# Token graph stage of a small language-model tower: the odd groups' table loads on GpSimd's queue, id rows behind the scalings, norms and weight products inside the batch loop

## The chip, the cores and the metric

One core of a Trainium2 chip runs the whole program. The metric is the device time of one execution in microseconds. The core has five engines with an instruction stream each: TensorE (PE, matmuls, with its weight loads as PEld), VectorE (DVE), ScalarE (ACT), GpSimd (POOL) and SyncE (SP, which only issues DMAs here). An engine works through its stream in order; semaphores order the engines among each other. ACTq and SPq in the profile are the streams of ScalarE and SyncE as they issue DMAs.

## What is computed

The input is 128 sequences of 128 token ids. Three stages follow one another; each adds to the stream `h`. Only the first is touched by the change:

```python
mask = si != 0; equal = si == si.transpose(0, 2, 1)
rel = equal * tril * mask * mask.transpose(0, 2, 1)       # per sequence, 128 x 128
A_in = rel / where(rel.sum(-2) == 0, 1, rel.sum(-2))
pos_index = (length - arange(T) * seq_mask) * seq_mask
pe = emb_table[pos_index]                                 # [B, T, 64]
pe = pe / maximum(sqrt(sum(pe * pe, axis=1)), 1e-12)
h = einsum('bji,bjh->bih', A_in, einsum('bth,oh->bto', pe, W_in)) + b_oah
...
h = h + relu_attention(layernorm(h))                      # causal, relu, row counts
h = h + head_attention_and_ffn(layernorm(h))              # 4 heads x 4 experts, softmax
```

## The kernel before

The sequences are worked on in 32 groups of four (`GB = 4`), in 16 pairs of an even group (u = 0) and an odd one (u = 1). The loop of the first stage, `token_graph`, has a three-step pipeline over the pairs: in round `it` an engine works on pair `it` in its first step, on `it - 1` in the next, and so on. `rounds` makes such a loop as code with a hardware loop, `rounds_out` writes all rounds out. Each engine runs its own:

- **SyncE and ScalarE**, `fetch` (L164): for group g, wait until the gather of the group three before is done (`ps_agg`), issue the load of the id rows (L171: four rows of ids, each broadcast to 128 partitions, 256 KB), and for each of the four sequences read a number from `a_row_i` into a register (L174) and issue a load of 128 table rows that starts there (L175, 32 KB). SyncE does it for the even groups, ScalarE for the odd ones. There are four buffers of each, so the loads of two pairs can be ahead.
- **VectorE**: `graph` makes the masks of pair `it` (L269, four operations a group, from `a_id_rows`, the keys and a constant); `mean` of pair `it - 1` (L277 to L282) divides the gathered sums by their counts; `store` of `it - 2` (L287) adds the bias and writes `h_all`; `statistics` of `it - 3` (L523), and after each fourth pair `moments` (L484 to L491).
- **TensorE**: `turn` of pair `it - 2` (L370, transposes of the means), `gather` of `it - 1` (L362, mask times table rows, with a column of ones for the counts), `project` of `it - 2` (L378, times `W_in`).
- **ScalarE**, behind its `fetch` of pair `it`: `turned` of pair `it - 2` (L320), the scaling of the turned means by one over their norm. Ahead of the first one it makes the inverse roots (L309, L311).

Ahead of the loop, in each engine's order, stand: on GpSimd memsets and the splitting of the counts into bits (L207 to L212); on VectorE eight shifts by these bits (L252, L254); on TensorE two transposes and six matmuls that give the sums of squares (L338 to L348), which VectorE copies and clamps (L256, L258); then the products of weights for the later stages, on TensorE `products_a` and `products_b` (L422 to L451, banks 4 to 7), on VectorE `vector_a` and `vector_b` (L432 to L463). TensorE waits for the last of them ahead of the loop. The stages are separated by barriers: the relu attention starts when all engines have left the first.

Of the kernel before, what the change touches and what calls it, by code (L numbers as in the profile page):

```python
# [20 lines left out]
ALU = mybir.AluOpType  # L21
# [3 lines left out]
B, T, H = 128, 128, 64  # L25
NH, NE, D = 4, 4, 16
GB = 4
NG = B // GB
# [95 lines left out]
def token_graph(nc, ins, M, ps, W, ln):  # L124
# [3 lines left out]
    with ctx:  # L128
# [34 lines left out]

        def fetch(eng, it, g, u, s, mine):  # L164


            if u != mine:
# [3 lines left out]
            eng.dma_start(id_rows[:, s, :, :], ins["x"][bass.ds(g * GB, GB), :].rearrange("(o b) t -> o b t", o=1)  # L171
                          .to_broadcast([128, GB, T])).then_inc(S[f"row_in{s}"], 16)
# [4 lines left out]
        with nc.Block() as block:  # L177
# [16 lines left out]
            def _(pool):  # L194
# [7 lines left out]
                for k in range(7, -1, -1):  # L202
# [5 lines left out]
                    if k:  # L208
# [3 lines left out]
                        pool.tensor_tensor(bit[:, 2, k:k + 1], bit[:, 3, k:k + 1], d, ALU.add).then_inc(S["rest"], 1)  # L212

            @block.vector
            def _(dve):
# [30 lines left out]
                for i in range(8):  # L246
                    k = 7 - i
# [7 lines left out]
                dve.wait_ge(S["ps_placed"], 1)  # L255
                dve.tensor_copy(placed_t[:].rearrange("p c b -> p (c b)"), ps[2][:, 0:2 * B]).then_inc(S["placed_t"], 1)  # L256
                dve.wait_ge(S["ps_sums"], 1)
                dve.tensor_scalar(inv[:], ps[3][:, 0:B // 2], 1e-24, None, ALU.max).then_inc(S["sums"], 1)  # L258
# [39 lines left out]
                rounds_out(NG // 2, [(0, graph), (1, mean), (2, store), (3, statistics)])  # L298

            @block.scalar  # L300
            def _(act):
# [22 lines left out]
                rounds(act, NG // 2, [(0, lambda it, g, u, s: fetch(act, it, g, u, s, 1)), (2, turned)])  # L324

            @block.tensor
            def _(pe):
# [6 lines left out]
                pe.wait_ge(S["sq0"], 2)  # L334
                pe.wait_ge(S["row"], 1)
                pe.wait_ge(S["placed"], 8)
                for c in range(2):
                    m = pe.transpose(ps[2][:, c * B:(c + 1) * B], placed[:, 0, c * T:(c + 1) * T], ident)  # L338
                m.then_inc(S["ps_placed"], 1)
                pe.wait_ge(S["placed_t"], 1)  # L340
                pe.wait_ge(S["rows2"], 1)
                pairs = row[0:1, :].rearrange("o (p k) -> o k p", k=2)
                used = placed_t[:].rearrange("j c (p k) -> j c k p", k=2)
                for k in range(2):
                    r = slice(k * H, (k + 1) * H)
                    pe.matmul(ps[3][r, 0:B // 2], sq0[0:1, r], pairs[:, k, :], start=True, stop=False)
                    pe.matmul(ps[3][r, 0:B // 2], rows2[:, 0, :], used[:, 0, k, :], start=False, stop=False)
                    m = pe.matmul(ps[3][r, 0:B // 2], rows2[:, 1, :], used[:, 1, k, :], start=False, stop=True)  # L348
                m.then_inc(S["ps_sums"], 1)
                W.products_a(pe)  # L350
                W.products_b(pe)
                pe.wait_ge(W.S["done"], 1)
# [28 lines left out]
                rounds_out(NG // 2, [(2, turn), (1, gather), (2, project)])  # L381
# [3 lines left out]
class Weights:  # L385
# [33 lines left out]
    def products_a(self, pe):  # L419
        pe.wait_ge(self.S["in"], self.loaded)  # L420
        for k in range(NH * NE):
            pe.matmul(self.ps[4][0:D, k * D:(k + 1) * D], self.wq_o[:, k, :], self.wk_o[:, k // NE, :], start=True, stop=True)  # L422
        for k in range(2):
            r = slice(k * H, (k + 1) * H)
            pe.matmul(self.ps[5][r, 0:H], self.w4[:, 0, :], self.w4[:, 1, :], start=True, stop=True)
# [1039 lines left out]
```

## Time and profile before

| | us |
|---|---|
| median of 3 runs (1035.51 to 1036.18) | 1036.1 |
| the profiled execution | 1035.35 |
| its span, first to last instruction | 1033.5 |
| TensorE busy in it | 937.5 |
| VectorE busy | 778.8 |
| ScalarE busy | 506.7 |
| GpSimd busy | 284.9 |

The profile is of one execution; its span leaves out what lies around the first and the last instruction. Times in the timeline are counted from the span's start. "Busy" leaves out the issuing of DMAs and the reading of registers, so that an engine's stream can be full while the engine counts as idle; the reader sees that in the timeline, in the lines of ACTq and SPq. The granted clock of TensorE, 1.00 at full speed, is given by stretch; over the span its mean is 0.951. The first stage takes the first 136 us of the span.

### The profile page before, as it was taken

What the parts mean: (1) busy time and instruction counts of PE and PEld (TensorE: products, weight loads), DVE (VectorE), ACT (ScalarE), POOL (GpSimd) and SP (SyncE); (2) the same over time, 40 slices, a digit from 0 to 9 for tenths busy, and PEclk for the clock granted to TensorE, in tenths of its full rate; (3) what the DMA queues carried; (4) which work ended last, traced back from release to release, by engine and by line L of the source; (5) the groups of instructions that cost most, each with busy time, mean ns of one, the idle gap of its engine ahead of it and who ended that gap; (6) DMA issues with size and microseconds to landing.
All of it is one profiled execution on the core that took longest, in us unless ns stands there. A gap on an engine that the chain in (4) does not pass through costs nothing.

```text
span 1033.5 us, 24935 instructions
## 1 busy us (share of the span) xinstructions
PE 937.5 (91%) x8968; PEld 606.7 (59%) x8968; DVE 778.8 (75%) x2259; ACT 506.7 (49%) x916; POOL 284.9 (28%) x401
## 2 busy tenths in 40 slices
PE   2877969976999999999999999999999999868885
PEld 1877959974555555555555555555555555435554
DVE  4588846676778888888888888888888887737775
ACT  0111233333556555655566556655655565426663
POOL 3000044411023223322332233223322332243443
PEclk9986589997999999999999999999999999969997
DMA  4255300000000000000000000000000000000112
GB/s 111 79 126 128 98 2 2 1 1 22 14 23 14 13 14 23 14 13 14 23 14 13 14 23 14 13 14 23 14 14 14 23 14 14 3 0 21 48 45 52
DMA packets 52853, 29.07 MB, mean 28 GB/s; under 512 B 41954, under 2 KB 44402, under 8 KB 52738
## 3 DMA queue, kind: packets, MB, share of 16 engines
q1 hardware_dynamic: 40194, 20.82, 8.2%
q10 hardware_dynamic: 12544, 6.71, 2.5%
q8 instruction: 73, 1.20, 0.5%
q14 instruction: 42, 0.34, 0.1%
HBM read 13.87 MB, written 4.19 MB: 17 GB/s over the span
## 4 chain that ended last, share of the span: by engine, by line
PE 68%; DVE 3%; issue 2%; POOL 2%; ACT 1%; SPq 0%; DMA 0%; POOLq 0%; ACTq 0%
PE bank L1054 13%; PE bank L1066 12%; PE bank L1073 11%; PE bank L1042 9%; PE bank L1028 7%; PE bank L1058 3%; PE bank L1043 3%; PE bank L1010 2%; POOL c_qk L1237 2%; PE bank L1018 2%; PE bank L1371 2%; PE bank L1385 1%; PE bank L1364 1%; DVE c_qk L1257 1%; ACT c_p L950 1%
## 5 line engine op out<-in xcount | busy, mean ns | idle before, releaser
L950 ACT ACTIVATE c_p<-bank 128x1024 f32<-128x1024 f32 x256 | 248.1, 1021 | 250.2 <-PE bank L1058 250.2
L804 DVE TENSOR_REDUCE c_nmax<-bank 128x4 f32<-128x512 f32 (+3 forms) x512 | 226.1, 484 | 56.1 <-PE bank L1043 54.1
L744 POOL TENSOR_TENSOR c_oz<-c_oz,c_gs 128x256 f32<-128x256 f32 x128 | 78.3, 645 | 485.8 <-DVE c_gs L846 485.8
L1054 PE MATMUL bank<-c_qk 32*128 32x512 f32 x1024 | 146.0, 640 | 1.1 <-DMA c_qk<-c_nmax_t 1.1
L1042 PE MATMUL bank<-c_kbd,c_qk 128*128 128x512 bf16 (+3 forms) x512 | 137.9, 309 | 2.5 <-DVE c_nmax L804 2.5
L1066 PE MATMUL bank<-c_p,c_v 128*32 128x512 f32 x1024 | 136.4, 604 | 4.0 <-ACT c_p L950 3.9
L1073 PE MATMUL bank<-w_sel,c_om 128*128 128x84 f32 x1024 | 137.4, 277 | 0.8 <-DVE c_om L813 0.8
L1073 PEld LDWEIGHTS bank<-w_sel,c_om 128*128 128x128 f32 x1024 | 124.1, 191 | 18.1 <-DVE c_om L813 1.7
L1054 PEld LDWEIGHTS bank<-c_qk 32*128 32x128 f32 x1024 | 40.0, 182 | 107.8 <-ACT c_qk L936 50.3
L813 DVE TENSOR_TENSOR c_om<-bank,c_live 128x512 f32<-128x512 f32 x128 | 88.1, 688 | 18.7 <-PE bank L1066 12.1
L1043 PE MATMUL bank<-w_tri,w_onehot 128*128 128x128 bf16 x512 | 94.7, 217 | 0.0
L936 ACT ACTIVATE c_qk<-bank,w_b_q 128x512 f32<-128x512 f32 x128 | 80.8, 684 | 27.9 <-PE bank L1028 27.8
L1042 PEld LDWEIGHTS bank<-c_kbd,c_qk 128*128 128x128 bf16 x512 | 49.6, 97 | 59.5 <-issue 30.2
L1058 PEld LDWEIGHTS bank<-w_onehot,w_low 32*128 32x128 bf16 x2048 | 43.2, 93 | 69.1 <-issue 69.1
L1028 PE MATMUL bank<-c_xt,w_q 64*128 64x256 f32 x512 | 73.5, 407 | 0.0
L825 DVE TENSOR_TENSOR c_oz<-bank,c_rs 128x320 f32<-128x320 f32 x128 | 62.9, 491 | 4.4
L320 ACT ACTIVATE a_xt<-bank,a_inv 128x128 f32<-128x128 f32 x64 | 18.3, 368 | 70.7 <-issue 49.6
L822 DVE RECIPROCAL c_rs<-bank 128x16 f32<-128x16 f32 x128 | 32.9, 257 | 25.0 <-PE bank L1073 24.2
L1058 PE MATMUL bank<-w_onehot,w_low 32*128 32x128 bf16 x2048 | 51.4, 214 | 0.0
L1028 PEld LDWEIGHTS bank<-c_xt,w_q 64*128 64x128 f32 x512 | 45.9, 190 | 8.2 <-ACT c_qk L936 0.4
L1043 PEld LDWEIGHTS bank<-w_tri,w_onehot 128*128 128x128 bf16 x512 | 50.2, 98 | 0.7
L362 PE MATMUL bank<-a_pe_rows,a_rel 128*128 128x65 f32 x256 | 44.6, 348 | 2.4 <-DVE a_rel L269 2.4
(190 smaller groups left out, 1439.4 us busy)
## 6 DMA issues: line engine op xcount, KB each, us to landing
c_kbd<-c_qk SPq DMA_DIRECT2D x128, 64.0 KB, 2.0
a_id_rows<-in_x SPq DMA_DIRECT2D x16, 256.0 KB, 3.4
a_id_rows<-in_x ACTq DMA_DIRECT2D x16, 256.0 KB, 3.6
c_qk<-c_nmax_t SPq DMA_DIRECT2D x256, 4.0 KB
out_h<-c_qk SPq DMA_DIRECT2D x16, 256.0 KB, 2.6
a_pe_rows<-in_table SPq DMA_DIRECT2D x64, 32.0 KB, 2.5
a_pe_rows<-in_table ACTq DMA_DIRECT2D x64, 32.0 KB, 2.5
cst<-in_consts SPq DMA_DIRECT2D x1, 642.0 KB, 4.6
```

The costliest lines, as they stand in the source:

```text
L744: i = pool.tensor_tensor(o, o, w.to_broadcast([T, NE, NH, D]), ALU.mult)
L804: i = dve.tensor_reduce(nmax[:, u, b // 2, :, b % 2, a], MB[(3 * b + j) % 2][:, at:at + NH * w] .rearrange("p (n w) -> p n w", n=NH), X, A ...
L813: dve.tensor_tensor(om[:, b % 2].rearrange("p e (a s) -> p a e s", a=NBLK), OB.rearrange("p (a e s) -> p a e s", a=NBLK, e=NE), live[:, q ...
L936: i = act.activation(Q[:, q].rearrange("p b (a e s) -> p e b a s", a=NBLK, e=NE)[:, e].rearrange("p (k r) a s -> p k r a s", r=2), pair(ba ...
L950: act.activation(P[:, b % 2, 2 * h:2 * h + 2, :].rearrange("p n c -> p (n c)"), banks[:, 2 * h * 512:(2 * h + 2) * 512], ACT.Exp).then_inc ...
L1028: m = pe.matmul(ps[bank + r][:, k * 2 * T:(k + 1) * 2 * T], w_q[rows, 2 * half + k, :], xt[rows, q % 2, :], start=True, stop=True)
L1042: pe.matmul(o, x[:, 1::2], k[:, :, 1::2], start=(at == 0), stop=False, skip_group_check=True)
L1043: m = pe.matmul(o[:, :, a * BLK:w], onehot[:], tri[:], start=False, stop=True, skip_group_check=True)
L1054: pe.matmul(ps[n], K[r, q, b, :], Q[r, q, b, :], start=True, stop=False, skip_group_check=True)
L1058: m = pe.matmul(ps[n][:, a * T:(a + 1) * T], low[r, a, :], onehot[r, :], start=False, stop=True, skip_group_check=True)
L1066: m = pe.matmul(OB[32 * n:32 * n + 32, :], V[:, q, b, n, :], P[:, b % 2, n, :], start=True, stop=True)
L1073: m = pe.matmul(ZB[:, e * Z_COLS:(e + 1) * Z_COLS], om[:, b % 2, e, :], sel[:, e, :], start=True, stop=True)
```

## The change

- ScalarE no longer issues table loads. GpSimd does it for the odd groups, behind its bit arithmetic, with the same waits, register reads and sizes. The id rows of the odd groups stay with ScalarE, as `odd_rows`.
- In ScalarE's round, `turned` of pair `it - 2` now comes first, and the id rows of pair `it` behind it.
- `rounds_out` takes `behind`, a table of work to put ahead of the round that follows the named one. Norms go behind round 1 on TensorE and VectorE; the products a behind round 3 on TensorE, with VectorE's part behind round 4; the products b behind rounds 5 and 6. They use banks 2 and 3, which the loop doesn't.

```diff
-def rounds_out(pairs, stages):
+def rounds_out(pairs, stages, behind=None):
     last = max(late for late, _ in stages)
     for it in range(pairs + last):
+        if behind and it - 1 in behind:
+            behind[it - 1]()
         for late, f in stages:
...
+        def rows(eng, g, s):
+            eng.dma_start(id_rows[:, s, :, :], ins["x"][bass.ds(g * GB, GB), :].rearrange("(o b) t -> o b t", o=1)
+                          .to_broadcast([128, GB, T])).then_inc(S[f"row_in{s}"], 16)
...
             at_least(eng, S["ps_agg"], g - 3)
-            eng.dma_start(id_rows[:, s, :, :], ins["x"][bass.ds(g * GB, GB), :].rearrange("(o b) t -> o b t", o=1)
-                          .to_broadcast([128, GB, T])).then_inc(S[f"row_in{s}"], 16)
+            if mine == 0:
+                rows(eng, g, s)
             for q in range(GB):
                 first = eng.value_load(row_i[0:1, bass.ds(g * GB + q, 1)], min_val=0, max_val=T)
                 eng.dma_start(pe_rows[:, s, q, 0:H], table[bass.ds(first, T), :]).then_inc(S[f"pe_in{s}"], 16)
...
+                pool.wait_ge(S["row_i"], 1)
+                pool.wait_ge(S["ones"], 4)
+                rounds(pool, NG // 2, [(0, lambda it, g, u, s: fetch(pool, it, g, u, s, 1))])
...
-                dve.wait_ge(S["ps_placed"], 1)
...
                 dve.wait_ge(S["consts"], 16)
-                W.vector_a(dve)
-                W.vector_b(dve)
+                def norms():
+                    dve.wait_ge(S["ps_placed"], 1)
...
-                rounds_out(NG // 2, [(0, graph), (1, mean), (2, store), (3, statistics)])
+                rounds_out(NG // 2, [(0, graph), (1, mean), (2, store), (3, statistics)],
+                           {1: norms, 4: lambda: W.vector_a(dve), 6: lambda: W.vector_b(dve)})
...
-                rounds(act, NG // 2, [(0, lambda it, g, u, s: fetch(act, it, g, u, s, 1)), (2, turned)])
+                def odd_rows(it, g, u, s):
+                    if u == 1:
+                        at_least(act, S["ps_agg"], g - 3)
+                        rows(act, g, s)
+
+                rounds(act, NG // 2, [(2, turned), (0, odd_rows)])
...
-                W.products_a(pe)
-                W.products_b(pe)
-                pe.wait_ge(W.S["done"], 1)
+                def weights():
+                    pe.wait_ge(S["sums"], 1)
+                    W.products_a(pe)
...
-                rounds_out(NG // 2, [(2, turn), (1, gather), (2, project)])
+                rounds_out(NG // 2, [(2, turn), (1, gather), (2, project)], {1: norms, 3: weights, 5: lambda: W.products_b(pe)})
```

ScalarE's stream, before, around the scaling of pair 0 (L320): the last table load of pair 2, the inverse roots, the scaling, then the loads of pair 3 (L171 id rows, L174 register read, L175 table rows).

```order
L174 TENSOR_LOAD a_row_i
L174 ISA x2
L175 ISA
L175 DMA a_pe_rows<-in_table 128x64
L309 ACTIVATE a_inv<-a_inv 128x64
L311 ACTIVATE a_inv<-a_inv 128x64
L320 ACTIVATE a_xt<-bank,a_inv 128x128 x4
L171 DMA a_id_rows<-in_x 128x512
```

The same place in the change (L330 is the scaling, L167 the id rows): those of pairs 0 and 1, the inverse roots, the scaling of pair 0, the id rows of pair 2, the scaling of pair 1, the id rows of pair 3.

```order
L167 DMA a_id_rows<-in_x 128x512 x2
L319 ACTIVATE a_inv<-a_inv 128x64
L321 ACTIVATE a_inv<-a_inv 128x64
L330 ACTIVATE a_xt<-bank,a_inv 128x128 x4
L167 DMA a_id_rows<-in_x 128x512
L330 ACTIVATE a_xt<-bank,a_inv 128x128 x4
L167 DMA a_id_rows<-in_x 128x512
```

The table loads are gone from the stream, and each id load has moved from ahead of a scaling to behind it.

TensorE's stream, before, at the end of the weight products (L447 to L451) and the start of the loop (L362 gather, L370 turn, L378 project):

```order
L449 MATMUL bank<-w_wv_d,w_hl_d 128x16
L451 MATMUL bank<-w_hl_d,w_qk_d 32x1 x4
L362 MATMUL bank<-a_pe_rows,a_rel 128x65 x8
L370 MATMUL bank<-cst,a_agg 128x128 x4
L362 MATMUL bank<-a_pe_rows,a_rel 128x65 x8
L378 MATMUL bank<-a_w_in,a_xt 128x128 x4
```

In the change, around the start of the second products (L464 to L468) in round 6: they follow the turning of pair 3 (L387), the gather of pair 4 (L379) and the projection of pair 3 (L395).

```order
L387 MATMUL bank<-cst,a_agg 128x128 x4
L379 MATMUL bank<-a_pe_rows,a_rel 128x65 x8
L395 MATMUL bank<-a_w_in,a_xt 128x128 x4
L464 MATMUL bank<-w_qk_d,w_hl_d 64x128
L465 MATMUL bank<-w_wv_d,w_hl_d 64x16
```

The products have moved from ahead of all gathers to between the projection of pair 3 and the turning of pair 4.

GpSimd's stream in the change, at the end of the bit arithmetic (L213 to L218), behind which stood nothing of this stage before:

```order
L213 TENSOR_SCALAR a_bit<-a_bit 128x1 x2
L180 TENSOR_LOAD a_row_i
L180 ISA x2
L181 ISA
L181 DMA a_pe_rows<-in_table 128x64
```

The register reads (L180) and table loads (L181) of the odd groups have come behind the bits.

## Rows read from the trace of the kernel before

**Rows 1.** Timeline ahead of the loop: start us, us, engine line op out<-in

```profile
16.47 0.39 POOL L207 TENSOR_SCALAR a_bit<-a_bit 128x1 f32<-128x1 f32 x2
...
17.91 0.66 PE L338 MATMUL bank<-cst,a_placed 128*128 128x128 f32 x2 [11.54 <-DVE a_placed L254]
...
21.24 0.23 DVE L258 TENSOR_SCALAR a_inv<-bank 128x64 f32<-128x64 f32 x1 [2.20 <-PE bank L348]
...
22.95 0.41 DVE L432 TENSOR_SCALAR w_qk_d<-bank 16x256 f32<-16x256 f32 x1 [1.49 <-PE bank L426]
...
24.17 0.69 PE L447 MATMUL bank<-w_qk_d,w_hl_d 16*64 16x128 f32 x4 [1.38 <-DVE w_vo L438]
...
24.34 0.42 DVE L458 CAST w_low<-cst 128x512 bf16<-128x512 f32 x1
...
31.50 0.69 DVE L460 COPY w_q<-bank 128x512 f32<-128x512 f32 x1 [6.75 <-PE bank L451]
...
32.44 4.28 DVE L269 SCALAR_TENSOR_TENSOR a_rel<-a_id_rows,a_key_t,cst 128x128 f32<-128x128 int32 x16
```

**Rows 2.** Timeline of the loop: loads, scaling, masks and means

```profile
37.50 0.34 ACTq L171 DMA_DIRECT2D a_id_rows<-in_x  x1
...
41.05 1.14 DVE L269 SCALAR_TENSOR_TENSOR a_rel<-a_id_rows,a_key_t,cst 128x128 f32<-128x128 int32 x4 [0.64 <-DMA a_id_rows<-in_x]
...
42.10 0.26 ACT L309 ACTIVATE a_inv<-a_inv 128x64 f32<-128x64 f32 x1 [40.10 <-issue]
...
42.74 0.37 ACT L320 ACTIVATE a_xt<-bank,a_inv 128x128 f32<-128x128 f32 x1
...
43.25 0.43 DVE L282 TENSOR_TENSOR a_agg<-bank,a_rn 128x256 f32<-128x256 f32 x1
...
59.19 2.17 DVE L269 SCALAR_TENSOR_TENSOR a_rel<-a_id_rows,a_key_t,cst 128x128 f32<-128x128 int32 x8
...
62.42 0.42 DVE L282 TENSOR_TENSOR a_agg<-bank,a_rn 128x256 f32<-128x256 f32 x1
...
126.22 0.42 DVE L282 TENSOR_TENSOR a_agg<-bank,a_rn 128x256 f32<-128x256 f32 x1
...
127.08 1.14 ACT L320 ACTIVATE a_xt<-bank,a_inv 128x128 f32<-128x128 f32 x4 [2.07 <-PE bank L370]
```

**Rows 3.** Timeline of one period on ScalarE and its queue

```profile
62.93 0.34 ACTq L171 DMA_DIRECT2D a_id_rows<-in_x  x1
...
64.06 3.73 ACTq L175 DMA_DIRECT2D a_pe_rows<-in_table  x4
...
68.14 0.88 ACT L320 ACTIVATE a_xt<-bank,a_inv 128x128 f32<-128x128 f32 x3 [5.17 <-PE bank L362]
...
68.88 0.34 ACTq L171 DMA_DIRECT2D a_id_rows<-in_x  x1
...
68.90 0.38 ACT L320 ACTIVATE a_xt<-bank,a_inv 128x128 f32<-128x128 f32 x1
```

**Rows 4.** One stretch: us, busy us (instructions) by engine, clock, DMA, GB/s

```profile
53.00:123.00 70.00, 56.62 (x312) 54.52 (x312) 60.57 (x283) 12.57 (x44) 0.00 (x0) 0.69 0.50 126
```

**Rows 5.** Timeline of the loop on TensorE: a pair at either level

```profile
90.02 1.90 PE L362 MATMUL bank<-a_pe_rows,a_rel 128*128 128x65 f32 x16
...
118.46 2.07 PE L378 MATMUL bank<-a_w_in,a_xt 128*128 128x128 f32 x8
...
121.18 3.52 PE L362 MATMUL bank<-a_pe_rows,a_rel 128*128 128x65 f32 x16
```

**Rows 6.** Timeline of the loop on SyncE's queue, one pair's table loads

```profile
67.93 3.81 SPq L175 DMA_DIRECT2D a_pe_rows<-in_table  x4
```

**Rows 7.** The page's DMA issues: count, KB each, median us to landing

```profile
a_pe_rows<-in_table SPq DMA_DIRECT2D x64, 32.0 KB, 2.5
```

**Rows 8.** The line that loads id rows, on ScalarE's queue, 30 to 125 us

```profile
L171 ACTq DMA_DIRECT2D a_id_rows<-in_x x14: 339/344/380, 37.5 to 118.6; - x14
...
DMA to landing us min/median/max: 3.1/3.6/3.8
```

**Rows 9.** Timeline of the stage's end on VectorE

```profile
135.73 0.19 DVE L491 SCALAR_TENSOR_TENSOR b_ln_squares<-b_ln_apart,b_ln_squares 128x32 f32<-128x32 f32 x1
```

More of the change, by code:

```diff
@@ L333, in _ @@
                 pe.transpose(ps[1][:, 0:B], idf[:], ident).then_inc(S["ps_id"], 1)
[L334 to L349, printed above, removed]
@@ L350, in _, with norms @@
-                W.products_a(pe)
-                W.products_b(pe)
-                pe.wait_ge(W.S["done"], 1)
+                def norms():
+                    pe.wait_ge(S["sq0"], 2)
+                    pe.wait_ge(S["row"], 1)
+                    pe.wait_ge(S["placed"], 8)
+                    for c in range(2):
+                        m = pe.transpose(ps[2][:, c * B:(c + 1) * B], placed[:, 0, c * T:(c + 1) * T], ident)
+                    m.then_inc(S["ps_placed"], 1)
+                    pe.wait_ge(S["placed_t"], 1)
+                    pe.wait_ge(S["rows2"], 1)
+                    pairs = row[0:1, :].rearrange("o (p k) -> o k p", k=2)
+                    used = placed_t[:].rearrange("j c (p k) -> j c k p", k=2)
+                    for k in range(2):
+                        r = slice(k * H, (k + 1) * H)
+                        pe.matmul(ps[3][r, 0:B // 2], sq0[0:1, r], pairs[:, k, :], start=True, stop=False)
+                        pe.matmul(ps[3][r, 0:B // 2], rows2[:, 0, :], used[:, 0, k, :], start=False, stop=False)
+                        m = pe.matmul(ps[3][r, 0:B // 2], rows2[:, 1, :], used[:, 1, k, :], start=False, stop=True)
+                    m.then_inc(S["ps_sums"], 1)
@@ L436, in vector_a @@
             r = slice(k * H, (k + 1) * H)
[L437 to L438 removed]
+            dve.tensor_copy(self.w_qk[r, r], self.ps[3][r, 0:H]).then_inc(self.S["built"], 1)
+            dve.tensor_copy(self.w_vo[r, r], self.ps[3][r, H:2 * H]).then_inc(self.S["built"], 1)
     def products_b(self, pe):
@@ L446, in products_b @@
                 rows = slice(r * H, (r + 1) * H)
[L447 to L449 removed]
+                pe.matmul(ps[2][rows, n * 128:(n + 1) * 128], hl_d[:, n, 0:H], qk_d[:, n].rearrange("d e c -> d (e c)"), start=True, stop=True)
+                pe.matmul(ps[3][rows, n * D:(n + 1) * D], hl_d[:, n, 0:H], self.wv_d[:, n, :], start=True, stop=True)
+            pe.matmul(ps[3][:, 128 + n * D:128 + (n + 1) * D], hl_d[:, n, H:H + 128], self.wv_d[:, n, :], start=True, stop=True)
             for e in range(NE):
[L451 removed]
+                m = pe.matmul(ps[3][32 * n:32 * n + 32, H + e:H + e + 1], qk_d[:, n, e, :], hl_d[:, n, H:H + 1], start=True, stop=True)
         m.then_inc(self.S["ps_b"], 1)
@@ L459, in vector_b @@
         dve.wait_ge(self.S["ps_b"], 1)
-        dve.tensor_copy(self.w_q[:].rearrange("p e (n c) -> p n e c", n=NH), ps[6].rearrange("p (n e c) -> p n e c", n=NH, e=NE))
-        dve.tensor_copy(self.w_v[:], ps[7][:, 0:H])
-        dve.tensor_copy(self.b_q[:], ps[7][:, H:H + NE])
-        dve.tensor_copy(self.b_v[:], ps[5][:, 0:H]).then_inc(self.S["done"], 1)
+        dve.tensor_copy(self.w_q[:].rearrange("p e (n c) -> p n e c", n=NH), ps[2].rearrange("p (n e c) -> p n e c", n=NH, e=NE))
+        dve.tensor_copy(self.w_v[:], ps[3][:, 0:H])
+        dve.tensor_copy(self.b_q[:], ps[3][:, H:H + NE])
+        dve.tensor_copy(self.b_v[:], ps[3][:, 128:128 + H]).then_inc(self.S["done"], 1)
 class LayerNorm:
```

20 lines of the change are left out of this document (7 added, 13 removed).

## Prediction, made before the changed kernel ran

> **What bounds the kernel now.** The change touches only the first stage, so I read that stage's timeline first. The loop over the sixteen pairs of groups starts on VectorE at 32.44 us [rows 1]. Ahead of it lies a stretch in which the loads of pairs 0 and 1 are long issued and GpSimd is done at 16.47 + 0.39 = 16.86, while TensorE and VectorE do the norms (17.91 to 21.24 + 0.23 = 21.47) and then the weight products (to 32.4). Next I look for the period of the loop. The last mean of pair 1 ends at 43.25 + 0.43 = 43.68, that of pair 14 at 126.22 + 0.42 = 126.64 [rows 2]: 82.96 us for 13 periods, 6.38 each. What fills a period is ScalarE's instruction stream: it issues the id rows at 62.93 and four table loads from 64.06 to 67.79, scales from 68.14, and issues the next id rows at 68.88 [rows 3]. TensorE waits for the scalings and VectorE for TensorE. VectorE is busy for 60.57 of 70 us at a granted clock of 0.69 [rows 4]; at 70 / 6.38 = 11 periods that is 5.5 us a pair. TensorE needs from 118.46 to 121.18 + 3.52 = 124.70, 6.2 us, for a pair without a wait of its own where it runs at the lower of its levels (1.2 GHz), with 3.52 for the gather; where that takes 1.90 (2.4 GHz) the pair is some 6.2 x 1.90 / 3.52 = 3.3 [rows 5]. So ScalarE's stream is the bound, TensorE's low level just under it, VectorE's work 0.9 under it.
>
> **Part 1: the start of the loop.** With norms and products gone from the front, VectorE starts the masks of pair 0 at 17.8, as its last shift ends (TensorE, which waits for it, goes on at 17.91), 14.6 us earlier. The stage doesn't gain as much, since the odd groups' table rows now come from GpSimd, queued behind its bit arithmetic that ends at 16.86. No row shows a load issued by GpSimd. On SyncE four loads with their register reads take 3.81 us from the first issue to the end of the last, so one each (3.81 - 0.33) / 3 = 1.16 [rows 6]. That is the lower end, c = 1.16 a load: the same register read stands ahead of each, and nothing in the rows speaks for less. For the upper end I keep the 0.83 that isn't the issue and take four times SyncE's issue of 0.33: c = 2.1. I choose 1.5, nearer to SyncE's row, which moves the same bytes. Then:
> - four loads issued by 16.9 + 6.0 = 22.9, landed 2.5 later [rows 7]: 25.4
> - the gather of group 1, half of 3.52: 27.2
> - the norms, which stand in TensorE's order ahead of turning pair 0, 17.91 to 21.47 = 3.6 [rows 1]: 30.8
> - ScalarE's logarithm and exponential, from 42.10 to the first scaling at 42.74, 0.6 [rows 2]: 31.4
> - three scalings to the start of the fourth and with it the issue of pair 2's odd id rows. Four take 1.14 and one 0.37, so 0.8: 32.2
> - from that issue to the mask of the odd group, 41.05 - 37.50 = 3.55, a wait that the trace has [rows 2]: 35.8
> - from there to the end of the pair's last mean: the masks of a pair start at 59.19, those of its odd group half of 2.17 later, and the mean ends at 62.42 + 0.42 = 62.84, so 2.6: 38.4.
> Against 43.68 the loop is **5.3 us ahead** at the end of pair 1's means.
>
> **Part 2: the period, where a wait takes the place of the one removed.** ScalarE no longer issues table loads, some 4.8 us of its stream a pair, and that bound goes. But with the scales first, ScalarE waits for the turned pair k-2, and queued behind this wait is the load of pair k's odd id rows, for which VectorE waits soonest. This closes a ring: last mean of pair k-2, turn, scaling, issue of the id rows of pair k, landing, mask of its odd group, means of pair k-1 (behind that mask in VectorE's order), turn of pair k-1. Its length: from the end of a mean (126.64) to the start of the fourth scaling after it (127.08 + 0.77 = 127.85) 1.2 [rows 2], at the higher level less; I take 1.1. The id rows are issued as that scaling starts (68.88 beside 68.90 [rows 3]). Then 3.55 to the mask and 2.6 to the end of the means: **7.25 us** against 6.38. From issue to landing the odd id rows took 3.1 / 3.6 / 3.8 at least, in the median and at most [rows 8], so the ring is 6.7 to 7.6 long. Before, ScalarE waited only for the gather of pair k-2 and issued the same load ahead of the scalings, by 68.14 - 62.93 = 5.2 us. Thirteen periods make 13 x 7.25 = 94.3, less 82.96 = **+11.3 us**. VectorE is idle for 7.25 - 5.5 = 1.75 in each, all of it ahead of that mask; TensorE for 7.25 - 6.2 = 1.05 ahead of the turn at the lower level, 3.9 at the higher.
> The Trainium skill (DMA: Bandwidth & Descriptors, Issuing engines are not separate DMA queues) says that issuing DMAs from several engines saves only the sequencers' issue time, usually small beside the transfer. The rows show here that just this time is ScalarE's bound, so the trace gives it more weight than the rule does; nothing of the sum hangs on it.
>
> **Part 3: what moved into the loop.** The first products stand ahead of turning pair 2, which lies in the ring: from 21.2, where the norms' matmuls end, to 22.95, where VectorE takes them up [rows 1], 1.7 less the idle 1.05 or more: 0 to 0.7, I take **0.4**. The second products stand ahead of turning pair 4: 24.17 to 31.50, 7.3 us. The same cover of 1.05 or 3.9 leaves 6.2 or 3.4, and less if small matmuls speed up with the clock; I take **5.0**. Of VectorE's parts the first, four copies and a scaling (22.95 to the casts, 1.1), lies in its idle 1.75. The second comes right after the moments of pairs 0 to 3, six instructions like the one of 0.19, 1.0 together [rows 9]; with three casts (0.42 and two smaller, 0.7) and four copies (31.50 to 32.44, 1.0) it is 2.7 against 1.75: **+1.0**. SyncE issues what it did. The tail, from the last mean of pair 14 to the end of the moments (126.64 to 135.92 [rows 9]), stays, and the stages behind it start at a barrier and shift.
>
> **Sum:** -5.3 + 11.3 + 0.4 + 5.0 + 1.0 = +12.4 us. The profiled execution took 1035.35 with a span of 1033.5, 0.75 less than the median of 1036.1; the difference is carried to the median: **1048.5 us**.
>
> **Rivals.**
> **GpSimd becomes the bound (slower still).** For: 64 loads with a register read each stand in one stream, and it starts only at 16.9. Against: it decides only from 4 c = 7.25, c = 1.81, and GpSimd's two operations at 16.47 take about 0.2 each. At c = 2.1 the last load is issued at 16.9 + 64 x 2.1 = 151.3 and landed at 153.8; a group's gather of 1.8 follows, and then the tail's 9.3 without its turn and gather (2.6), 6.7: 162.3 against 135.9, +26.4, **1062.5 us**.
> The Trainium skill (SBUF — State Buffer, Who interferes with whom) says that VectorE's copies in its 2-port mode block GpSimd, whose queue needs it to write descriptors. Of the loop's VectorE work only the three casts of 0.7 us copy within SBUF, so by that rule it would be under 1 us, once.
> **The odd id rows come in time (faster).** One mechanism: the ring closes inside VectorE's own 5.8 us a pair (5.5 and the moments' share). It decides if issue to mask takes 5.8 - 1.1 - 2.6 = 2.1 or less, with TensorE at its higher level. Then 13 x 5.8 - 83.0 = -7.6, the start -5.3, the second products 7.3 - (5.8 - 3.3) = 4.8, and VectorE's parts, now without cover, 2.8: -5.3, **1030.8 us**. For it: ScalarE's stream does empty. Against: 3.1 is the least of 14 landings.
> **Short links (no change).** A ring of 6.7 (+4.1), loads at c = 1.16 (start -6.7), products half as long at the higher level (3.65 - 3.4 = 0.3), VectorE's part 1.0: -1.3, **1034.8 us**.
>
> **How the numbers follow.** Forecast 0.66, GpSimd as the bound 0.18, in time 0.09, short links 0.07. A measurement of this kernel tells about 0.2% (2 us) from no change. Slower 0.84, same 0.07, faster 0.09. The range's lower end has a ring of 6.8 (+5.4), a start of -6.7, products 3.4 and VectorE 0.5: +2.6, 1039. Its upper end takes in the case of GpSimd as the bound: 1064.
>
> **What would show it.** Masks of pair 0 near 17.8; pair 1's last mean ending near 38.4; then a period of 7.2 us in which the odd mask waits about 1.7 us for the DMA of the id rows; ScalarE's stream short; the turn of pair 4 late by 3.4 to 6.2 us; the next stage 12 us later. If TensorE's gather waits for table rows each pair, GpSimd is the bound. The prediction is wrong if the masks don't wait for the odd id rows.

## The result, and the profile after

| | before | changed |
|---|---|---|
| median (4 runs each, the runs of before timed beside the change) | 1036.14 us | 1052.66 us |
| lowest to highest | 1035.51 to 1038.15 | 1051.77 to 1053.67 |
| ratio, 95% interval | | 1.0157 [1.0142, 1.0172] |
| profiled execution / its span | 1035.35 / 1033.5 | 1051.77 / 1050.1 |

The change costs 16.5 us; the forecast was 12.4. The first stage shows where. The timeline of the changed kernel at its start (start us, us, engine line op out<-in, idle before and its releaser), on VectorE, GpSimd and TensorE; it answers to [rows 1]:

```profile
17.57 4.29 DVE L278 SCALAR_TENSOR_TENSOR a_rel<-a_id_rows,a_key_t,cst 128x128 f32<-128x128 int32 x16
17.94 0.76 POOL L181 DMA_DIRECT2D a_pe_rows<-in_table  x1 [1.20 <-issue]
...
24.79 1.94 PE L379 MATMUL bank<-a_pe_rows,a_rel 128*128 128x65 f32 x8 [3.90 <-DMA a_pe_rows<-in_table]
...
34.52 1.14 DVE L278 SCALAR_TENSOR_TENSOR a_rel<-a_id_rows,a_key_t,cst 128x128 f32<-128x128 int32 x4 [3.10 <-DMA a_id_rows<-in_x]
...
36.72 0.42 DVE L291 TENSOR_TENSOR a_agg<-bank,a_rn 128x256 f32<-128x256 f32 x1
```

The masks start at 17.57. TensorE waits once, for 3.90 us, for the first loads of GpSimd, and the last mean of pair 1 ends at 36.72 + 0.42 = 37.14 where it was 43.68 [rows 2]: the loop is 6.5 us ahead here. All of that is gone by pair 5. A period late in the loop, which answers to [rows 2, 3]:

```profile
94.96 0.42 DVE L291 TENSOR_TENSOR a_agg<-bank,a_rn 128x256 f32<-128x256 f32 x1
...
95.59 1.29 ACT L330 ACTIVATE a_xt<-bank,a_inv 128x128 f32<-128x128 f32 x4 [6.08 <-PE bank L387]
...
95.92 3.52 PE L379 MATMUL bank<-a_pe_rows,a_rel 128*128 128x65 f32 x16
...
96.62 0.34 ACTq L167 DMA_DIRECT2D a_id_rows<-in_x  x1
...
100.07 1.15 DVE L278 SCALAR_TENSOR_TENSOR a_rel<-a_id_rows,a_key_t,cst 128x128 f32<-128x128 int32 x4 [1.97 <-DMA a_id_rows<-in_x]
...
102.02 1.43 PE L387 MATMUL bank<-cst,a_agg 128*128 128x128 f32 x4 [0.77 <-DVE a_agg L291]
...
102.28 0.42 DVE L291 TENSOR_TENSOR a_agg<-bank,a_rn 128x256 f32<-128x256 f32 x1
```

This is the ring, link by link. The mean ends at 95.38. ScalarE had been idle for 6.08 us, until the turn; it scales from 95.59, and the id rows of the next pair's odd group go out at 96.62, 1.24 after the mean. VectorE's mask of that group starts 3.45 later, at 100.07, having waited 1.97 us for that very DMA, and the pair's last mean ends 2.63 after that, at 102.70. The sum is 7.32 us. TensorE pauses too, 0.77 us ahead of its turn. Over the whole first stage the waits (engine line waited for: us in total, times, longest us) are:

```profile
ACT a_xt L330 <- PE bank L387: 95.3, 15, 12.4
POOL a_pe_rows L181 <- issue: 83.0, 64, 9.1
DVE a_rel L278 <- DMA a_id_rows<-in_x: 30.7, 13, 7.7
...
PE bank L387 <- DVE a_agg L291: 8.9, 12, 1.3
...
PE bank L379 <- DMA a_pe_rows<-in_table: 3.9, 1, 3.9
```

VectorE waits for the odd id rows in 13 places. TensorE waits for table rows only in the one place at the start, so GpSimd keeps up. The groups of GpSimd's load line give its durations in ns, first and last start, and the time from issue to landing; the line below them, from the page, is SyncE's load of the same size in the same kernel:

```profile
L181 POOL DMA_DIRECT2D a_pe_rows<-in_table x64: 534/534/761, 17.9 to 133.7; - x64
...
DMA to landing us min/median/max: 1.6/2.1/4.7
...
a_pe_rows<-in_table SPq DMA_DIRECT2D x64, 32.0 KB, 1.8
```

The longest period lies around the second products. The timeline between 57 and 73 us:

```profile
57.98 0.70 PE L464 MATMUL bank<-w_qk_d,w_hl_d 16*64 16x128 f32 x4
...
59.38 0.42 DVE L291 TENSOR_TENSOR a_agg<-bank,a_rn 128x256 f32<-128x256 f32 x1
...
65.21 1.12 PE L387 MATMUL bank<-cst,a_agg 128*128 128x128 f32 x4
66.11 0.88 ACT L330 ACTIVATE a_xt<-bank,a_inv 128x128 f32<-128x128 f32 x3 [12.37 <-PE bank L387]
...
70.22 1.14 DVE L278 SCALAR_TENSOR_TENSOR a_rel<-a_id_rows,a_key_t,cst 128x128 f32<-128x128 int32 x4 [7.69 <-DMA a_id_rows<-in_x]
...
72.42 0.42 DVE L291 TENSOR_TENSOR a_agg<-bank,a_rn 128x256 f32<-128x256 f32 x1
```

The turn of pair 4 waits behind 7.2 us of products (57.98 to 65.21), and the last mean of pair 5 ends at 72.84, 13.04 after that of pair 4 at 59.80. The window of the middle of the loop (us, then busy us and count on TensorE, its weight loads, VectorE, ScalarE, GpSimd, then granted clock, DMA share, GB/s) answers to [rows 4]:

```profile
53.00:123.00 70.00, 63.70 (x320) 58.22 (x319) 49.06 (x231) 10.54 (x35) 18.17 (x35) 1.00 0.41 100
```

VectorE has fallen from 60.57 to 49.06 busy, while TensorE is at 63.70, and its 16-matmul gather takes 3.51 or 3.52 in every period from 45 us on, the lower of its levels (1.2 GHz), where before it took 1.90 to 2.8 in nine of the fourteen from there on, and 3.52 in the others [rows 5]. At the end of the stage:

```profile
138.66 0.42 DVE L291 TENSOR_TENSOR a_agg<-bank,a_rn 128x256 f32<-128x256 f32 x1
...
139.62 3.52 PE L379 MATMUL bank<-a_pe_rows,a_rel 128*128 128x65 f32 x16
...
146.09 1.23 PE L395 MATMUL bank<-a_w_in,a_xt 128*128 128x128 f32 x8 [0.33 <-ACT a_xt L330]
...
150.66 0.19 DVE L508 SCALAR_TENSOR_TENSOR b_ln_squares<-b_ln_apart,b_ln_squares 128x32 f32<-128x32 f32 x1
...
151.19 0.42 DVE L579 COPY b_keep<-cst 128x128 f32<-128x128 f32 x2 [0.34 <-PEq L183]
```

From the last mean of pair 14, 139.08, to the end of the moments, 150.85, it takes 11.77 us, where it was 9.28 [rows 2, 9]. The accounts, from the ends of last means:

| stretch | before | changed | difference | forecast |
|---|---|---|---|---|
| up to the last mean of pair 1 | 43.68 | 37.14 | -6.5 | -5.3 |
| 13 periods, pair 1 to pair 14 | 82.96 | 101.94 | +19.0 | +17.7 |
| last mean of pair 14 to end of moments | 9.28 | 11.77 | +2.5 | 0 |
| moments to the end of the execution | 899.4 | 900.9 | +1.5 | 0 |
| sum | 1035.35 | 1051.77 | +16.4 | +12.4 |

(The fourth row is the profiled execution's time less the end of the moments.) Within the periods: the plain ones of the second half took 7.2 to 7.5 us, that with the first products 8.15, that with the second 13.04, those with VectorE's two parts 7.6 and 7.84.

### The profile page after: what moved, and what is told of

It is laid out like the page before. It is cut to its first block, busy times and chain, and to the rows that moved or that the text cites. A ratio compares the mean times of both kernels' runs of the same rounds, so it can differ in the third digit from the quotient of the medians.

```text
span 1050.1 us, 24975 instructions
## 1 busy us (share of the span) xinstructions
PE 959.0 (91%) x8968; PEld 620.2 (59%) x8968; DVE 777.5 (74%) x2259; ACT 507.8 (48%) x915; POOL 319.0 (30%) x466
## 4 chain that ended last, share of the span: by engine, by line
PE 67%; DVE 3%; issue 2%; POOL 2%; ACT 1%; SPq 0%; DMA 0%; POOLq 0%; ACTq 0%
PE bank L1071 13%; PE bank L1083 12%; PE bank L1090 10%; PE bank L1059 9%; PE bank L1045 6%; PE bank L1075 3%; PE bank L1060 3%; PE bank L1027 2%; POOL c_qk L1254 2%; PE bank L1035 2%; PE bank L1388 2%; PE bank L1402 1%; PE bank L1381 1%; DVE c_qk L1274 1%; PE bank L1020 1%
## 5 line engine op out<-in xcount | busy, mean ns | idle before, releaser
L379 PE MATMUL bank<-a_pe_rows,a_rel 128*128 128x65 f32 x256 | 56.6, 412 | 16.5 <-DVE a_rel L278 12.6
L379 PEld LDWEIGHTS bank<-a_pe_rows,a_rel 128*128 128x128 f32 x256 | 56.6, 333 | 17.1 <-issue 17.1
L330 ACT ACTIVATE a_xt<-bank,a_inv 128x128 f32<-128x128 f32 x64 | 19.6, 364 | 96.1 <-PE bank L387 95.3
L181 POOL DMA_DIRECT2D a_pe_rows<-in_table x64 | 34.5, 538 | 83.0 <-issue 83.0
L278 DVE SCALAR_TENSOR_TENSOR a_rel<-a_id_rows,a_key_t,cst 128x128 f32<-128x128 int32 x128 | 36.0, 348 | 30.8 <-DMA a_id_rows<-in_x 30.7
```

What stands on the lines that cost most here:

```text
L379: m = pe.matmul(ps[u][:, q * 66:q * 66 + H + 1], rel[:, s, q, :], pe_rows[:, s, q, :], start=True, stop=True)
```

## The experiments

The theory: the order of ScalarE's round (scales first) closes the ring, and the ring is the loss; the GpSimd loads and the work in the loop are each small gains. Rival A: GpSimd's loads are too slow or too late. Rival B: the products and norms in the loop cost more than they give. Rival C: VectorE or TensorE is the bound, and the ring only shows where their lateness falls. All diffs are against the changed kernel; each ratio is to the kernel before, timed beside it. The kernels were timed in four sets with medians of before from 1037.15 to 1038.19, so ratios are compared, not times.

### One part undone at a time: e1 to e4

**e1** turns ScalarE's round around.

```diff
-                rounds(act, NG // 2, [(2, turned), (0, odd_rows)])
+                rounds(act, NG // 2, [(0, odd_rows), (2, turned)])
```

> The changed kernel with one thing undone: on ScalarE the id rows of pair k stand ahead of the scalings of pair k-2 again; the table loads stay on GpSimd, norms and products in the loop. Theory (the ring): the 7.3 us period goes, the odd masks no longer wait for their id rows, the period falls to 5.8 to 6.2 us, bound by VectorE's 5.8 or TensorE's 6.2 at its lower level; 13 periods save about 15 to 18 us against the changed kernel, of which the products, now without cover, take back about 2. About 1035 us (1031 to 1039). Rival (the loss comes from GpSimd's loads or from the products in the loop): the period stays near 7.3 and the time near 1052.

Measured: 1028.78 us, 0.9907 [0.9878, 0.9937], from 1026.08 to 1036.03. That is below the 1031 to 1039 that was expected. The timeline around the same place, in the execution of 1036.03:

```profile
96.16 2.18 DVE L278 SCALAR_TENSOR_TENSOR a_rel<-a_id_rows,a_key_t,cst 128x128 f32<-128x128 int32 x8
96.61 0.36 ACTq L167 DMA_DIRECT2D a_id_rows<-in_x  x1
...
99.39 0.42 DVE L291 TENSOR_TENSOR a_agg<-bank,a_rn 128x256 f32<-128x256 f32 x1
...
99.79 1.29 ACT L330 ACTIVATE a_xt<-bank,a_inv 128x128 f32<-128x128 f32 x4 [5.01 <-PE bank L387]
```

The id rows now go out 3.2 us ahead of the scaling that stood before them, all eight masks of a pair run in one stretch of 2.18 us, and VectorE waits for id rows 0.8 us in the whole stage. One line is worth 2.5% of the kernel; all other code is as in the change. Rival A falls here.

**e2** puts norms and both products back in front of the loop and keeps the rest.

```diff
-                rounds_out(NG // 2, [(0, graph), (1, mean), (2, store), (3, statistics)],
-                           {1: norms, 4: lambda: W.vector_a(dve), 6: lambda: W.vector_b(dve)})
+                norms()
+                W.vector_a(dve)
+                W.vector_b(dve)
+                rounds_out(NG // 2, [(0, graph), (1, mean), (2, store), (3, statistics)])
...
-                rounds_out(NG // 2, [(2, turn), (1, gather), (2, project)], {1: norms, 3: weights, 5: lambda: W.products_b(pe)})
+                norms()
+                weights()
+                W.products_b(pe)
+                pe.wait_ge(W.S["done"], 1)
+                rounds_out(NG // 2, [(2, turn), (1, gather), (2, project)])
```

> The changed kernel with norms and weight products back in front of the loop, on TensorE and VectorE; loads and ScalarE's order as changed. Theory (the ring): the loop starts at 32.4 us again, mean of pair 1 ends near 45.5, then 13 plain periods of 7.3 make 95, the tail at TensorE's lower level 11.8: next stage near 152.5, about 1053 to 1054 us, so the same as the changed kernel within 2 us: what the early start gives, the products in the ring take back. Rival (the products moved into the loop are the main loss): 6 to 8 us faster than the changed kernel, 1045.

Measured: 1053.72 us, 1.0142 [1.0123, 1.0162]. The mean of pair 1 ends at 45.63 and that of pair 14 at 140.88: 95.25 for 13 periods, 7.33 each. The ring is there without any work in the loop. Rival B falls: moving the work made no difference that can be told (1.0142 beside 1.0157), because what it gives at the start it takes in the ring.

**e3** is e2 with e1's line too, so that only the issuer of the odd table rows differs from before.

> Only the odd groups' table loads on GpSimd: id rows ahead of the scalings on ScalarE as before, norms and products in front as before. Theory (ScalarE's stream was the bound, GpSimd's 1.23 us a load is enough): periods of 5.8 to 6.0 us instead of 6.38, so 5 to 8 us faster than the kernel before: 1028 to 1031 us. Rival (GpSimd's loads cost): 1036 or more, with the gathers waiting for table rows.

Measured: 1030.33 us, 0.9922 [0.9901, 0.9943]. The window answers to [rows 4]:

```profile
53.00:123.00 70.00, 58.08 (x348) 54.42 (x348) 65.84 (x312) 14.55 (x48) 24.59 (x46) 0.76 0.47 127
```

From 44.62 to 118.83 are 13 periods of 5.71 us (6.38 before). VectorE is busy for 65.84 of the 70 us between 53 and 123, where it was 60.57: taken from ScalarE's stream, the table loads had indeed been the bound, and VectorE, now back to back in periods down to 5.25, is the next.

**e4** keeps the loads and the round of before and has only the norms and products in the loop.

```diff
-                rounds(act, NG // 2, [(2, turned), (0, odd_rows)])
+                rounds(act, NG // 2, [(0, lambda it, g, u, s: fetch(act, it, g, u, s, 1)), (2, turned)])
...
-            if mine == 0:
-                rows(eng, g, s)
+            rows(eng, g, s)
...
-                pool.wait_ge(S["row_i"], 1)
-                pool.wait_ge(S["ones"], 4)
-                rounds(pool, NG // 2, [(0, lambda it, g, u, s: fetch(pool, it, g, u, s, 1))])
```

> Only the norms and weight products inside the loop: all loads and ScalarE's order as before. Theory: the means of pair 1 end about 11 us earlier (near 32), the period stays ScalarE's 6.4, in which TensorE at its lower level has 0.2 us free, so the second products cost 6 to 7 us, the first 1 to 1.7 and VectorE's parts 2: together -2, about 1034 us (1031 to 1037). Rival (the products hide in TensorE's pauses): 1026.

Measured: 1033.63 us, 0.9954 [0.9939, 0.9969]; 4.6 us under the 1038.19 of before, where some 2 had been expected. The four say: GpSimd's loads alone gain 0.8%, the work in the loop alone 0.5%, and scaling first costs 2.5% with the work in the loop and 2.2% without it.

### What else stands in the ring: e6, e8

**e8** leaves the ring, and cuts the second products into four, one head at a time, ahead of the turns of pairs 7, 9, 11 and 13. (The function takes the heads to do; VectorE's part goes behind round 16.)

```diff
-                rounds_out(NG // 2, [(2, turn), (1, gather), (2, project)], {1: norms, 3: weights, 5: lambda: W.products_b(pe)})
+                rounds_out(NG // 2, [(2, turn), (1, gather), (2, project)], {1: norms, 3: weights, 8: lambda: W.products_b(pe, [0]), 10: lambda: W.products_b(pe, [1]),
+                            12: lambda: W.products_b(pe, [2]), 14: lambda: W.products_b(pe, [3])})
```

> The changed kernel (ring kept) with the second products cut into heads as in e5. Theory (each stretch of added work hides behind TensorE's pause of 0.7 to 1.0 us once per period): 4 x (1.8 - 0.9) = 3.6 us instead of the 5.7 that one block costs, so about 2 us faster than the changed kernel: 1050 to 1051. Rival: no difference.

Measured: 1049.03 us, 1.0108 [1.0082, 1.0135]; the next stage starts at 148.3 instead of 151.19. Four pieces of 1.8 us cost 0.8 each in their periods (7.9 to 8.1 beside 7.3), 3.2, where one of 7.2 cost 5.7. The pause of TensorE ahead of its turn, some 1 us a period, is a cover that each period offers once. (VectorE's part has moved too, from the loop to the tail, which takes 12.6 us here.)

**e6** adds work: four transposes into a bank that nothing else uses there, ahead of the turn of pairs 9 to 15, in TensorE's pause. Their result is not read.

```diff
                 def turn(it, g, u, s):
+                    if u == 0 and it >= 9:
+                        for p in range(4):
+                            pe.transpose(ps[2][:, p * T:(p + 1) * T], ident, ident)
                     pe.wait_ge(S["agg"], g + 1)
```

> The changed kernel with four more transposes of a constant into an unused bank ahead of the turn of each pair from 9 on, some 0.9 us at TensorE's lower level; the output is not touched. Theory (TensorE stays at its lower level because it pauses for 0.7 to 1.0 us in each period of the ring; this costs 2.5 us in the tail and 1.3 at the start of the next stage): without the pause the matmuls go to the higher level before the tail, which then takes 9.3 instead of 11.8 us; with up to 0.3 us more in each of 7 periods the sum is 2 to 4 us faster than the changed kernel: 1049 to 1051. Rival (the tail is long for another reason, or the pause isn't what keeps the level low): the gathers stay at 3.52, and the time is 0 to 2 us slower, 1053 to 1055.

Measured: 1049.29 us, 1.0118 [1.0092, 1.0143]: more work, and if anything less time, though its interval still touches the change's [1.0142, 1.0172]. TensorE's timeline (L386 is the filler) and the end of the moments:

```profile
108.94 2.50 PE L379 MATMUL bank<-a_pe_rows,a_rel 128*128 128x65 f32 x16
...
123.66 1.99 PE L379 MATMUL bank<-a_pe_rows,a_rel 128*128 128x65 f32 x16
...
130.51 3.37 PE L379 MATMUL bank<-a_pe_rows,a_rel 128*128 128x65 f32 x16
...
135.49 1.06 PE L386 MATMUL bank<-cst 128*128 128x128 f32 x4
...
137.54 1.90 PE L379 MATMUL bank<-a_pe_rows,a_rel 128*128 128x65 f32 x16
```

```profile
136.62 0.42 DVE L291 TENSOR_TENSOR a_agg<-bank,a_rn 128x256 f32<-128x256 f32 x1
...
146.32 0.19 DVE L511 SCALAR_TENSOR_TENSOR b_ln_squares<-b_ln_apart,b_ln_squares 128x32 f32<-128x32 f32 x1
```

From the second filler on the gathers take 1.90 to 3.37 us instead of 3.52. The tail, from 137.04 to 146.51, is 9.5 us again, where the change has 11.77. In the other profiled executions with the same work in the tail, its length goes with the gather of pair 15 in it: 9.0 to 9.6 us where that takes 1.90 to 2.39 (before, e4, e6, e10), 10.45 where it takes 2.41 (e7), 11.65 to 12.0 where it takes 2.83 to 3.52 (the change, e1, e2, e3). So the tail grew because TensorE came into it at its lower level.

What put it at that level is not shown. It isn't the ring alone, since e1, which has no ring, has a tail of 11.75 us, and e10, the same code once more, one of 9.00. Their gathers there:

```profile
122.95 3.52 PE L379 MATMUL bank<-a_pe_rows,a_rel 128*128 128x65 f32 x16
...
116.19 1.90 PE L379 MATMUL bank<-a_pe_rows,a_rel 128*128 128x65 f32 x16
```

Nor is it certain that the fillers raised it in e6: two gathers of its profiled execution, at 37.89 and 44.83, took 2.19 and 3.06 us long before the first filler.

### How the ring can be made longer: e11, e12

**e11** lengthens what seemed to be a link of it: each scaling of 128 columns becomes four of 32, so that ScalarE has sixteen to do for a pair.

```diff
-                        ins_ = act.activation(xt[:, u, p, :], ps[4 + u][:, p * T:(p + 1) * T], ACT.Copy,
-                                              scale=inv[:, bass.ds(2 * g + p, 1)])
+                        for k in range(0, T, 32):
+                            ins_ = act.activation(xt[:, u, p, k:k + 32], ps[4 + u][:, p * T + k:p * T + k + 32], ACT.Copy,
+                                                  scale=inv[:, bass.ds(2 * g + p, 1)])
```

> The changed kernel with each scaling cut into four of 32 columns, 16 operations a pair instead of 4, the same result. At about 0.2 us a piece the last one starts, and the odd id rows are issued, 1.8 us later in each period (3.1 us after the end of a mean instead of 1.3). Theory (the ring): every period is 1.8 us longer, 9.1 instead of 7.3; 13 or 14 of them add 23 to 26 us: 1076 to 1079. Rival (the period is set by VectorE, TensorE or GpSimd): ScalarE is idle for more than 5 us a period, so nothing changes, 1053.

Measured: 1057.03 us, 1.0189 [1.0165, 1.0212]. The expectation missed: the plain period stayed at 7.36 (7.30 in the change). The first odd load of the loop, and a late one:

```profile
32.26 0.33 ACTq L167 DMA_DIRECT2D a_id_rows<-in_x  x1
32.28 2.10 ACT L331 ACTIVATE a_xt<-bank,a_inv 128x32 f32<-128x32 f32 x11
...
97.22 0.43 DVE L291 TENSOR_TENSOR a_agg<-bank,a_rn 128x256 f32<-128x256 f32 x1
...
97.86 1.54 ACT L331 ACTIVATE a_xt<-bank,a_inv 128x32 f32<-128x32 f32 x8 [4.46 <-PE bank L388]
99.10 0.34 ACTq L167 DMA_DIRECT2D a_id_rows<-in_x  x1
99.24 1.59 ACT L331 ACTIVATE a_xt<-bank,a_inv 128x32 f32<-128x32 f32 x8
```

The id rows (99.10) go out ahead of eight scalings that stand before them in the stream (from 99.24), 1.45 us after the mean's end at 97.65; in the change it was 1.24. The first one (32.26) goes out ahead of eleven. So the DMA doesn't wait for the scalings to be done, nor for the last of them to start. What stands ahead of them in the stream is the wait for the turn of the odd group: that turn ends at 98.40 (in the change at 96.13), and the issue comes 0.70 us later (0.49 in the change). That this wait sets the issue is read from the order of the stream; the stream's own time for twelve more instructions may be the 0.2 us between the two. The 0.3% that the kernel lost beside the change (1.0189 beside 1.0157) lies mostly outside the plain period: up to the end of the moments it is 4.2 us behind, 1.05 of that before pair 1's last mean and 1.8 in the tail.

**e12** is e11 with the wait put where e11 had supposed it: ahead of the odd id rows ScalarE waits until the scalings of the pair are done, in place of the wait for the gather of the group four before. (The opening says three; `g - 3` is the number of gathers that must be done, and the last of these is that of group g - 4.)

```diff
-                        at_least(act, S["ps_agg"], g - 3)
+                        at_least(act, S["xt"], g - 3)
```

> e11 (each scaling in four pieces of 32 columns) with one wait more: ScalarE issues the odd id rows of pair k only when the odd group's last scaling of pair k-2 has ended. In e11 the issue came 1.45 us after the end of a mean (99.10 against 97.65), while the last piece ended at 100.83: ScalarE issues a DMA ahead of operations it has only queued. Theory (the ring, now held to the end of the scalings): the issue moves from 1.45 to 3.2 or 3.3 us after the mean, each of 13 to 14 periods gets 1.8 us longer, 9.1 to 9.2 instead of 7.36, and the time is 23 to 26 us above e11's 1057: 1080 to 1083. Rival (the period isn't set by the time from mean to the issue of these rows, but by TensorE's 6.2 us and its waits, as e11 seemed to say): 1057 to 1059.

Measured: 1081.93 us, 1.0433 [1.0411, 1.0456].

```profile
100.49 0.42 DVE L291 TENSOR_TENSOR a_agg<-bank,a_rn 128x256 f32<-128x256 f32 x1
...
104.28 0.34 ACTq L167 DMA_DIRECT2D a_id_rows<-in_x  x1
...
107.51 1.14 DVE L278 SCALAR_TENSOR_TENSOR a_rel<-a_id_rows,a_key_t,cst 128x128 f32<-128x128 int32 x4 [3.87 <-DMA a_id_rows<-in_x]
...
109.71 0.42 DVE L291 TENSOR_TENSOR a_agg<-bank,a_rn 128x256 f32<-128x256 f32 x1
```

From the mean's end at 100.91 to the issue it is now 3.37 us, 1.92 more than in e11, and the period goes from 7.36 to 9.2 (110.13 - 100.91; 9.1 to 9.4 in the plain ones but one of 10.0): 1.9 more. A link made longer makes each period longer by as much, with the same work. That is the ring, shown by its dose, and Rival C falls: TensorE's gathers take 3.52 us in both kernels and VectorE does the same masks.

### Towards a better version: e7, e5, e9, e10

**e7** gives the odd id rows to SyncE, behind the even ones, and leaves ScalarE only the scalings.

```diff
                 rows(eng, g, s)
+                at_least(eng, S["ps_agg"], g - 2)
+                rows(eng, g + 1, s + 1)
...
-                rounds(act, NG // 2, [(2, turned), (0, odd_rows)])
+                rounds(act, NG // 2, [(2, turned)])
```

> The changed kernel with the odd id rows issued by SyncE, right behind the even ones and ahead of its table loads; ScalarE only scales. Theory (the ring is closed only by the id rows' place behind the scalings): broken in this way too, the period falls to 5.6 to 6.0 us; SyncE then has some 5.6 us of issue in it. Like e1, 1026 to 1031 us. Rival (ScalarE's DMA issue as such, or the landing of the id rows, is the limit): a period above 7.

Measured: 1034.88 us, 0.9981 [0.9966, 0.9995], 4 us above the upper end of what was expected. The ring is gone (1.8% from the changed kernel), but a bound like that of before is back on another engine. SyncE's timeline:

```profile
95.65 0.94 SPq L167 DMA_DIRECT2D a_id_rows<-in_x  x2
97.58 4.10 SPq L183 DMA_DIRECT2D a_pe_rows<-in_table  x4
101.97 0.94 SPq L167 DMA_DIRECT2D a_id_rows<-in_x  x2
```

The stream takes 101.97 - 95.65 = 6.32 us a pair: 0.94 for the id rows, 0.99 to the first table load (0.83 of it goes with each load's register read), 4.10, and 0.29. I had counted 5.6. It binds late in the loop, from pair 9 on, in periods of 6.1 to 6.3 us; earlier ones go down to 5.25.

**e5** is e1 with the products by heads of e8.

> The id rows ahead of the scalings (as in e1), and the second products cut into their four heads, one head ahead of the turns of pairs 7, 9, 11 and 13, with VectorE's second part behind round 16. Theory (what products cost is their length less TensorE's pause, once per period): at periods near 5.5 to 5.8 with TensorE mostly at its higher level each head of 1.8 us or less finds 1 to 2.4 us free, so nearly all of the 6 us that the second products cost in e1 is saved: 1022 to 1025 us. Rival (they cost their full time wherever they stand, since the chain through TensorE is what the loop waits for): like e1, 1028.

Measured: 1027.58 us, 0.9894 [0.9861, 0.9928]. The 1022 to 1025 us that were expected did not come. **e9** is e5 with heads 0 and 1 behind rounds 8 and 12, and heads 2 and 3 and VectorE's part behind the loop, and **e10** is the kernel of e1 once more.

> As e5 (id rows ahead of the scalings, second products by heads), but heads 0 and 1 ahead of the turns of pairs 7 and 11, heads 2 and 3 and VectorE's second part behind the whole loop, where TensorE idles for 5.9 us until the next stage's first transposes (132.3 to 138.25 in the trace of the kernel before). Theory (products are free where TensorE waits anyway): 3.6 us of products end as VectorE's last moments do, and only the 1 us of VectorE's copies is added, while the loop is rid of two heads, 1 to 2 us each when TensorE is at its lower level: 1 to 3 us faster than e5, 1023 to 1026 us. Rival: the barrier comes later by the products' length, no gain, 1027 to 1029.

> e1 once more, on the same chip as e9 and in more rounds: the changed kernel with the id rows ahead of the scalings. In the first series its times lay between 1026 and 1036. Theory (products in one block ahead of the turn of pair 4 cost 6 us there): 2 to 4 us slower than e9. Rival: the same as e9.

Measured: e9 1029.83 us, 0.9927 [0.9907, 0.9947]; e10 1030.59 us, 0.9934 [0.9915, 0.9954]. The three can't be told from one another, nor from e1 (0.9907) or e3 (0.9922), so the gains expected of e9 over e5 and over e10 missed as well. Without the ring no gain from cutting the products can be seen. One reason may be that VectorE is the fuller engine there (busy for 38.12 of the 40 us between 75 and 115 in e1), but no run isolates it. The profiled executions of e1 and e10, the same code, start the next stage at 134.5 and 125.1 us. In e10 the second products met TensorE at its higher level (its four pieces from 51.11 to 56.0, with 0.44 for what takes 0.70 above); in e1 they took 0.70 apiece (56.25 to 63.5). Their tails took 11.75 and 9.00 us. This is more than the kernels differ by, and what decides the level there was not settled.

## Why the prediction was right, and where it failed

- **What bounds the kernel before**: right. Without the table loads in ScalarE's stream and without the ring (e3) the period fell from 6.38 to 5.71 us, and VectorE, said to be 0.9 below the bound at 5.5, is the next.
- **Start of the loop, -5.3**: measured -6.5, 1.2 better. About half of that is the term on GpSimd's load: one takes 0.53 to issue and 0.70 to the next, 1.23 in all, not the 1.5 that was chosen between 1.16 and 2.1, so that the fourth was issued by 22.29 instead of 22.9. The rest lies at the scalings: the id rows of pair 2 went out at 31.20, 0.16 after the first scaling started, where three scalings of 0.8 together had been put in, and the mask followed 3.3 later, not 3.55.
- **The ring, 7.25 a period, +11.3**: right in its links and size (1.24 + 3.45 + 2.63 = 7.32 beside 1.1 + 3.55 + 2.6). e1 takes it away with one line, e12 makes it longer. Its first link had the right length by a wrong reason: "the id rows are issued as that scaling starts" held in the period that was read, but e11 shows the issue ahead of eight or eleven scalings, with sixteen of them in the stream only 0.2 us later after the mean than with four.
- **First products, +0.4**: their period took 8.15, 0.8 over a plain one. **Second products, +5.0**: 13.04, +5.7. The cover was taken to be between 1.05 and 3.9 and came near its lower end (7.2 - 5.7 = 1.5), as TensorE stayed at its lower level. e8 shows the cover anew in each period. **VectorE's part, +1.0**: 7.84, +0.5.
- **"The tail ... stays"**: wrong, +2.5 us. The argument took the tail's length, 9.28, from a kernel in which TensorE came into it at its higher level for most of the gather (2.02). In the change it came in at the lower one (3.52), and the tail took 11.77. The pauses of the ring may have kept it there, and e6, which fills them, has the tail of before again; but e1 has the long tail without the ring, so the cause of the level stays open.
- **"The stages behind it ... shift"**: missed by 1.5 us. In the profiled executions of the other kernels here, from the start of the next stage on takes 899.9 to 901.8 us, with 899.1 before and 900.6 in the change. No run ties this to a part of the change; it stays open.
- **Rivals.** GpSimd as the bound (0.18): its condition c = 1.81 was not met, one load took 1.23; late in the loop GpSimd pauses some 3 us a pair ahead of its four loads, where its stream holds a wait for a gather. Id rows in time (0.09): landings stayed at 3.3 to 3.6. Short links (0.07): the ring wasn't at 6.7. The chances for slower (0.84) and the range up to 1064 held the result; a part of the upper half was there only for GpSimd. That the start came out better and the tail and the later stages worse partly cancelled in the total.

The miss of 4.1 us is then: start -1.2, periods +1.3 (ring and products), tail +2.5, stages behind +1.5.

The Trainium skill (DMA: Bandwidth & Descriptors, Issuing engines are not separate DMA queues) calls the saved issue time usually small beside the DMA itself. Here moving it off ScalarE was worth 0.8% of the kernel (e3) where nothing else was changed, and moving id rows onto SyncE (e7) made that engine's issue time a bound at 6.32 us a pair.

## What to carry to other kernels

When work is taken off a queue that is the bound, look at what else in that queue is needed soonest, and at what it now stands behind: here the gain of 0.8% (e3) turned into a loss of 1.4% (e2) because a load with 3.4 us to land was put behind a wait that depends on the consumer of the load before it. Trace such a ring link by link in the old profile; the sum of its links is the new period. In this ring, work put into the loop cost its length less the pause of that engine in that period, so small pieces in several periods cost less than one large piece (e8); without the ring no such gain was seen (e5, e9). And a tail's length goes with TensorE's level in it, which two executions of the same program had differently (e1, e10), so it shouldn't be carried over as fixed.

## What the runs showed of the hardware that was not expected

- The opening says that an engine works through its stream in order. In e11 ScalarE nevertheless issued a DMA before arithmetic instructions that stand ahead of it had started: eight late in the loop (issue at 99.10, the eight from 99.24), eleven in its first round (32.26, from 32.28). A wait for their result, put into the stream, held it back (e12: 104.28, after sixteen that started at 101.13 and took 2.96).
- A 32 KB load issued by GpSimd costs its stream 1.23 us, about as much as one of SyncE's (1.16). It landed in 2.1 us in the median, where SyncE's loads of the same size in the same kernel took 1.8; both are below the 2.5 of before [rows 7].
- In the change every gather of 16 matmuls took 3.51 or 3.52 us, TensorE's lower level, in a stage in which it was busy for 63.70 of 70 us. With four transposes more in its pause (e6) the last gathers took 1.90 to 3.37, and the kernel was 0.4% faster, at the edge of the noise. The granted clock doesn't tell the level: the change shows 1.00 and e6 0.50 between 60 and 75 us, and in both the gather takes 3.52. Here the level is read from the duration of one kind of matmul.
